# ViT tower on one core: the patch embedding turned around, with weight chunks stationary and loads of two image pairs

## The chip, the cores and the metric

The kernel runs on 1 core of one Trainium2 chip. The metric is the device time in microseconds (us) of one execution. Matrix work runs on TensorE (PE, its weight loads are PEld), elementwise work on VectorE (DVE), ScalarE (ACT) and GpSimd (POOL); SyncE (SP) issues most DMAs.

## The reference, cut to what matters

64 images of 3x224x224 are cut into 14x14 patches of 16x16 pixels. Each patch, 768 numbers, becomes a token of 128 numbers. Four transformer layers, an attention over distances, and a mixture of experts follow; the change does not touch them.

```python
patches = x.reshape(B, 3, GRID, P, GRID, P)
patches = patches.transpose(0, 2, 4, 1, 3, 5).reshape(B, NPATCH, 3 * P * P)
tok = patches @ conv_w + conv_b                      # (64, 196, 768) @ (768, 128)
h = jnp.concatenate([cls, tok], axis=1) + pos_embed
for i in range(DEPTH):                               # 4 layers: attention, MLP
    ...
```

## The kernel before, in words

All tensors are float32. The host lays x out as `[6 chunks, 128, 64*196]`: chunk c holds 128 of the 768 pixels of a patch, one per partition, and the columns run over the tokens of all images. The tokens of an image are worked in two halves of 98 (`P1` = 98), a pair of images is 4 such tiles or 392 columns, and there are 32 pairs (`PAIRS`).

The first stage, lines 65 to 161, is the patch embedding, a block of its own. It ends for all engines together, and the first layer (from line 163 on) starts behind it.

- SP (lines 83 to 104) loads the weights `wconv` once (line 85), then one pair after the other into `xt`, which has `NX` = 3 slots (line 88). A load of a pair is 128 partitions x 6 chunks x 392 columns, 1176 KB, in rows of 1568 bytes. A slot is loaded again once TensorE is through with its pair (`tok_ready`, lines 95 and 98). Behind the last load, line 102 writes the class rows of `h`.
- TensorE (lines 125 to 144): for each of the 4 tiles of a pair, 6 matmuls, one for each chunk, accumulate into `acc`. The stationary operand is 98 token columns of `xt`, and the moving one is the weight chunk, 128 columns (line 132). So each pair has 24 matmuls in the program and the result has tokens on partitions. In the trace each such matmul shows as two weight loads and two matmuls, 48 for a pair (1536 in all).
- DVE (lines 146 to 161) adds position and bias, `posb`, to the tokens in PSUM and writes them to `h`, two operations for a pair (line 159).
- ACT only issues four small loads of constants (lines 108 to 111). POOL makes the identity matrix `ident` and other constants (lines 113 to 123).

In the layers, each of which runs over the 32 pairs, some lines serve as measures. Line 707 has 2 matmuls for a pair and layer, 256 in the program's run, with 128x128 weights and 396 moving columns; line 652 has as many of the same shape. Line 698 transposes 99x128 four times for a pair and layer, 512 times in all, and line 609 transposes 128x99 through the identity, with 128 moving columns. Line 719 has matmuls with 99 columns of weights and 128 moving ones, as the embedding. Line 437 is an ACT copy of 128x396 out of PSUM.

```python
def embed(slot, b):
    for t in range(4):
        for c in range(CH):
            last = pe.matmul(acc[0:P1, b, t, :], xt[:, slot, c, t * P1:(t + 1) * P1], wconv[:, c, :],
                             start=(c == 0), stop=(c == CH - 1))
    last.then_inc(tok_ready, 1)
```

Of the kernel before, what the change touches and what calls it, by code (L numbers as in the profile page):

```python
# [9 lines left out]
def build(nc, A, out):  # L10
# [5 lines left out]
    ALU = mybir.AluOpType  # L16
    ACT = mybir.ActivationFunctionType
    AX = mybir.AxisListType

    IMAGES, NTOK, D = out.shape  # L20
# [5 lines left out]
    P1 = R - 1  # L26
    W = 2 * R
    W2 = 2 * W
    PAIRS = IMAGES // 2
    TILES = 2 * IMAGES  # L30
    CH = A["x"].shape[0]
# [7 lines left out]
    with top:  # L39
        def scope_tools(stack):  # L40
            def sb(name, shape, dt=f32):
                return stack.enter_context(nc.sbuf_tensor(name, shape, dt))

            def pb(name, shape, dt=f32):
                return stack.enter_context(nc.psum_tensor(name, shape, dt))

            def sem(name):
                return stack.enter_context(nc.semaphore(name))
            return sb, pb, sem

        sb, pb, sem = scope_tools(top)
        h = sb("h", [R, TILES, D])
        ident = sb("ident", [128, 128])
# [11 lines left out]
        with ExitStack() as st:  # L65
            sb, pb, sem = scope_tools(st)
            NX = 3
            xt = sb("xt", [128, NX, CH, 4 * P1])
            wconv = sb("wconv", [128, CH, D])
            pos = sb("pos", [P1, 2, D])  # L70
            convb = sb("convb", [P1, D])
            posb = sb("posb", [P1, 2, D])
            cls = sb("cls", [1, 2, D])
            clsrow = sb("clsrow", [1, D])
            acc = pb("acc", [128, 2, 4, D])

            x_in = [sem(f"x_in{i}") for i in range(NX)]
            w_in, consts_in, tok_ready, tok_taken = sem("w_in"), sem("consts_in"), sem("tok_ready"), sem("tok_taken")
            posb_ready, cls_ready, cls_out, ident_zero = sem("posb_ready"), sem("cls_ready"), sem("cls_out"), sem("ident_zero")

            block = st.enter_context(nc.Block())

            @block.sync
            def _(sp):
                sp.dma_start(wconv[:, :, :], A["conv_w"].rearrange("(c p) d -> p c d", p=128)).then_inc(w_in, 16)

                def load(pair, slot):
                    sp.dma_start(xt[:, slot, :, :], A["x"][:, :, bass.ds(pair * (4 * P1), 4 * P1)]
                                 .rearrange("c p n -> p c n")).then_inc(x_in[slot], 16)

                for i in range(NX):
                    load(i, i)
                with sp.Fori(0, PAIRS // NX - 1) as q:
                    for u in range(NX):
                        sp.wait_ge(tok_ready, q * NX + (u + 1))
                        load(q * NX + (NX + u), u)
                for i in range(PAIRS // NX * NX, PAIRS):
                    sp.wait_ge(tok_ready, i - NX + 1)
                    load(i, i % NX)

                sp.wait_ge(cls_ready, 1)
                sp.dma_start(h[P1:R, :, :], clsrow[0:1, :].rearrange("p (a d) -> p a d", a=1)
                             .to_broadcast([1, TILES, D])).then_inc(cls_out, 16)
                sp.wait_ge(cls_out, 16)

            @block.scalar
            def _(act):
                act.dma_start(pos[:, :, :], A["pos_embed"][0, 1:NTOK, :].rearrange("(t p) d -> p t d", p=P1)).then_inc(consts_in, 16)
                act.dma_start(convb[:, :], A["conv_b"].partition_broadcast(P1)).then_inc(consts_in, 16)
                act.dma_start(cls[:, 0, :], A["cls_token"][0]).then_inc(consts_in, 16)  # L110
                act.dma_start(cls[:, 1, :], A["pos_embed"][0, 0:1, :]).then_inc(consts_in, 16)

            @block.gpsimd
            def _(pool):
                pool.memset(ones[:, :], 1.0)
                pool.memset(ident[:, :], 0.0).then_inc(ident_zero, 1)
                pool.wait_ge(ident_zero, 1)
                pool.affine_select(out=ident[:, :], in_=ident[:, :], compare_op=ALU.not_equal, fill=1.0,
                                   base=0, pattern=[[-1, 128]], channel_multiplier=1)
                pool.memset(dup[:, :], 0.0).then_inc(dup_zero, 1)  # L120
                pool.wait_ge(dup_zero, 1)
                pool.affine_select(out=dup[:, :], in_=dup[:, :], compare_op=ALU.not_equal, fill=-3.0e38, base=-P1,
                                   pattern=[[0, 1]], channel_multiplier=1).then_inc(dup_ready, 1)

            @block.tensor
            def _(pe):
                pe.wait_ge(w_in, 16)

                def embed(slot, b):
                    for t in range(4):  # L130
                        for c in range(CH):
                            last = pe.matmul(acc[0:P1, b, t, :], xt[:, slot, c, t * P1:(t + 1) * P1], wconv[:, c, :],  # L132
                                             start=(c == 0), stop=(c == CH - 1))
                    last.then_inc(tok_ready, 1)

                for i in range(2):
                    pe.wait_ge(x_in[i], 16)
                    embed(i, i)
                with pe.Fori(0, (PAIRS - 2) // 6) as q:
                    for u in range(6):  # L140
                        slot = (u + 2) % NX
                        pe.wait_ge(x_in[slot], q * 32 + 16 * ((u + 2) // NX + 1))
                        pe.wait_ge(tok_taken, q * 6 + (u + 1))
                        embed(slot, u % 2)

            @block.vector
            def _(dve):
                dve.wait_ge(consts_in, 64)
                for t in range(2):
                    last = dve.tensor_tensor(posb[:, t, :], pos[:, t, :], convb[:, :], ALU.add)  # L150
                last.then_inc(posb_ready, 1)
                dve.tensor_tensor(clsrow[:, :], cls[:, 0, :], cls[:, 1, :], ALU.add).then_inc(cls_ready, 1)
                dve.wait_ge(posb_ready, 1)
                with dve.Fori(0, PAIRS // 2) as q:
                    for b in range(2):
                        dve.wait_ge(tok_ready, q * 2 + (b + 1))
                        dve.wait_ge(posb_ready, 1)
                        for im in range(2):
                            last = dve.tensor_tensor(h[0:P1, bass.ds(q * 8 + (4 * b + 2 * im), 2), :],
                                                     acc[0:P1, b, 2 * im:2 * im + 2, :], posb[:, :, :], ALU.add)  # L160
                        last.then_inc(tok_taken, 1)

        with ExitStack() as st:
            sb, pb, sem = scope_tools(st)
            f32r = mybir.dt.float32r
            COUPLES = HEADS // 2
            GROUPS = 2 * COUPLES
# [732 lines left out]
        sb, pb, sem = scope_tools(top)  # L900
        logits = sb("logits", [R, TILES, EXPERTS])
        with ExitStack() as st:
            sb, pb, sem = scope_tools(st)
# [16 lines left out]
            u = sb("r_u", [R, NU, 4, UW])  # L920
# [10 lines left out]
            g = sb("r_g", [R, 2, 4, D])  # L931
# [294 lines left out]
        sb, pb, sem = scope_tools(top)  # L1226
        index_all = sb("index_all", [128, E8, SL], i32)
        with ExitStack() as st:
            sb, pb, sem = scope_tools(st)
# [544 lines left out]
```

## Time and profile before

| | |
|---|---|
| median of 3 runs | 3526.24 us (3524.14 to 3540.95) |
| the profiled execution's own time | 3539.07 us |
| its span | 3537.3 us |
| mean granted TensorE clock in it | 0.901 of full speed |
| last operation of the first stage ends | 180.64 us from the span's start |
| busy: PE, DVE, POOL, ACT | 86%, 66%, 49%, 49% |

A row of a windows view has, for a stretch, the busy time of each engine with its instructions in brackets, then PEclk (the granted TensorE clock, 1.00 is 2.4 GHz and 0.50 is 1.2 GHz), the mean busy share of the 16 DMA engines, and GB/s. A timeline row has the start, the length of a merged run of instructions, engine, line, operation, output and input, the count, and in brackets the idle time before it and what ended it. Busy times of matmuls have modelled ends.

### The profile page before, as it was taken

The page shows a single profiled execution, that of the slowest core. Times are in us where ns is not written, and L with a number is a line of the kernel's source. Part 1 is how long each engine was busy: PE and PEld are TensorE (multiplying, and loading weights), DVE is VectorE, ACT ScalarE, POOL GpSimd, SP SyncE. Part 2 cuts the span into 40 slices and gives each one's busy share as a digit, 9 for nine tenths or more (in the row PEclk, how much of TensorE's full clock was granted, in tenths as well). Part 3 has the DMA queues.
Part 4 walks back from the last instruction along what each step waited for, and adds up shares of the span by engine and source line. Part 5 has one row for each costly group of instructions (what it writes and reads, how often), then busy time and mean ns, then how long its engine had stood idle before and what let it go on. Part 6 is the DMA issues. An engine that isn't in the chain of part 4 may idle for free. (4 is left out here: it accounts for less than half of the span.)

```text
span 3537.3 us, 91933 instructions
## 1 busy us (share of the span) xinstructions
PE 3032.6 (86%) x28678; PEld 2221.0 (63%) x28678; DVE 2324.2 (66%) x6213; ACT 1742.4 (49%) x3264; POOL 1749.4 (49%) x1982
## 2 busy tenths in 40 slices
PE   8969999887999998879999887999998767782685
PEld 8946666665666665746666575666666556672453
DVE  1137777685677776847777694677777789986200
ACT  0027777632577774337777532677764333340221
POOL 0055555265455543555555255455534566671677
PEclk9959999997799999969999996899999977885797
DMA  6633333201233330033333202333330001111233
GB/s 231 213 59 87 84 84 86 62 1 29 71 85 87 86 88 12 1 68 87 84 85 88 45 0 42 72 87 87 85 77 1 2 19 37 37 46 15 47 60 40
DMA packets 222735, 227.41 MB, mean 64 GB/s; under 512 B 54137, under 2 KB 220495, under 8 KB 222543
## 3 DMA queue, kind: packets, MB, share of 16 engines
q1 hardware_dynamic: 210952, 216.20, 25.3%
q0 software_dynamic: 11264, 8.66, 1.8%
q8 instruction: 100, 1.64, 0.2%
q14 instruction: 93, 0.75, 0.1%
q10 hardware_dynamic: 326, 0.15, 0.0%
HBM read 49.98 MB, written 17.51 MB: 19 GB/s over the span
## 5 line engine op out<-in xcount | busy, mean ns | idle before, releaser
L794 DVE TENSOR_REDUCE negmax<-ps 99x4 f32<-99x792 f32 x1024 | 1005.6, 982 | 323.1 <-PE ps L565 317.2
L425 ACT ACTIVATE probs<-ps 99x792 f32<-99x792 f32 x1024 | 847.4, 828 | 318.8 <-PE ps L548 289.6
L548 PE MATMUL ps<-Q,K 49*99 49x198 f32 x4096 | 447.6, 297 | 56.1 <-ACT probs L425 56.0
L581 PE MATMUL ps<-probs,V 99*32 99x198 f32 (+1 forms) x8192 | 461.3, 343 | 3.7 <-ACT probs L425 3.7
L565 PE MATMUL ps<-K,Q 48*99 48x198 f32 x4096 | 386.1, 268 | 26.7 <-DVE negmax L794 18.2
L548 PEld LDWEIGHTS ps<-Q,K 49*99 49x99 f32 x4096 | 262.4, 165 | 221.9 <-ACT probs L425 85.5
L371 POOL CAST hi<-xqk 128x396 fp32r<-128x396 f32 x256 | 131.4, 513 | 537.3 <-ACT xqk L444 521.9
L565 PEld LDWEIGHTS ps<-K,Q 48*99 48x99 f32 x4096 | 276.7, 170 | 42.8 <-DVE negmax L794 31.0
L581 PEld LDWEIGHTS ps<-probs,V 99*32 99x32 f32 (+1 forms) x8192 | 218.0, 111 | 102.0 <-ACT probs L425 4.4
L373 POOL TENSOR_TENSOR lo<-xqk,hi 128x396 fp32r<-128x396 f32 x256 | 266.2, 1040 | 20.5
L652 PE MATMUL ps<-yT,wqkv 128*128 128x396 f32 x512 | 264.4, 601 | 10.5 <-ACT xqk L444 5.8
L719 PEld LDWEIGHTS ps<-wfc,hid 128*99 128x99 f32 x2048 | 237.7, 166 | 38.3 <-issue 20.6
L719 PE MATMUL ps<-wfc,hid 128*99 128x128 f32 x2048 | 243.8, 273 | 0.0
L872 DVE TENSOR_SCALAR z<-h,mv,rstd 99x128 f32 (+1 forms) x512 | 237.0, 526 | 1.8 <-issue 0.9
L707 PE MATMUL ps<-zT,wfc 128*128 128x396 f32 x512 | 202.5, 519 | 0.0
L381 POOL TENSOR_TENSOR var<-mv,eps_t 99x4 f32<-99x4 f32 x128 | 25.5, 199 | 354.5 <-DVE mv L862 354.5
L444 ACT ACTIVATE xqk<-ps,bqkv 128x396 f32<-128x396 f32 x256 | 150.7, 589 | 83.9 <-PE ps L652 83.9
L502 ACT ACTIVATE hid<-ps,bfc 128x396 f32<-128x396 f32 x256 | 137.3, 587 | 111.0 <-PE ps L707 111.0
L823 DVE TENSOR_TENSOR h<-ps,h 99x256 f32 (+1 forms) x256 | 108.7, 424 | 121.3 <-PE ps L635 121.3
L342 POOL TENSOR_TENSOR rstd<-mv,eps_t 99x4 f32<-99x4 f32 x128 | 25.8, 201 | 326.9 <-DVE mv L756 326.9
L609 PE MATMUL ps<-ident,oU 128*99 128x128 f32 x1024 | 177.8, 297 | 1.2 <-ACT oU L460 1.2
L132 PE MATMUL acc<-wconv,xt 128*98 128x128 f32 x1536 | 170.1, 275 | 9.6 <-DMA xt<-in_x 9.6
(234 smaller groups left out, 5647.3 us busy)
## 6 DMA issues: line engine op xcount, KB each, us to landing
Q<-hi SPq DMA_DIRECT2D x512, 99.0 KB, 3.4
K<-hi SPq DMA_DIRECT2D x512, 99.0 KB, 3.5
xt<-in_x SPq DMA_DIRECT2D x32, 1176.0 KB, 5.3
Q<-lo SPq DMA_DIRECT2D x256, 99.0 KB, 3.5
K<-lo SPq DMA_DIRECT2D x256, 99.0 KB, 3.5
out_dram<-h SPq DMA_DIRECT2D x64, 98.0 KB
table<-r_g SPq DMA_DIRECT2D x64, 98.0 KB
Q<-mT SPq DMA_DIRECT2D x256, 6.2 KB
```

The lines of the kernel that those rows point to most:

```text
L132: last = pe.matmul(acc[0:P1, b, t, :], xt[:, slot, c, t * P1:(t + 1) * P1], wconv[:, c, :], start=(c == 0), stop=(c == CH - 1))
L373: pool.tensor_tensor(lo[:, i, :], xqk[:, i, :], hi[:, i, :].bitcast(f32), ALU.subtract).then_inc(parts_ready, 1)
L425: act.activation(probs[:, 2 * g:2 * g + 2, :], ps[0:R, 0:2, 0:2 * W], ACT.Exp, scale=SCALE).then_inc(probs_ready, 1)
L548: last = pe.matmul(ps[0:R, o, t * W:(t + 1) * W], K[rows, b, c, im * W + t * R:im * W + (t + 1) * R], Q[rows, b, c, im * W:(im + 1) * W], ...
L565: last = pe.matmul(ps[0:R, 2 + o, t * W:(t + 1) * W], Q[rows, b1, c, im * W + t * R:im * W + (t + 1) * R], K[rows, b1, c, im * W:(im + 1) ...
L581: last = pe.matmul(ps[32 * i:32 * i + 32, 4, c * W:(c + 1) * W], V[0:rows_k, bv, im * 2 + tk, hd, :], probs[0:rows_k, im * HEADS + hd, tk ...
L609: last = pe.transpose(ps[0:R, 6, (2 * t + c) * 128:(2 * t + c + 1) * 128], oU[:, c * W + t * R:c * W + (t + 1) * R], ident[:, :])
L652: pe.matmul(ps[:, 5, 0:W2], wqkv[:, i * D:(i + 1) * D], yT[:, :], start=True, stop=True).then_inc(qk_ps, 1)
L707: last = pe.matmul(ps[:, 2 + 2 * b + c, 0:W2], wfc1[:, c * D:(c + 1) * D], zT[:, b, :], start=True, stop=True)
L719: last = pe.matmul(ps[0:R, 6 + b, t * D:(t + 1) * D], hid[:, b, c, t * R:(t + 1) * R], wfc2[:, c, :], start=(c == 0), stop=(c == 1))
L794: dve.tensor_reduce(negmax[:, im, :, :, c].rearrange("p t o -> p o t"), ps[0:R, 2:4, 0:2 * W].rearrange("p o (t c) -> p o t c", t=2), AX.X ...
L872: last = dve.tensor_scalar(z[:, b, t, :], h[:, bass.ds(p * 4 + t, 1), :].rearrange("p a d -> p (a d)"), mv2[:, b, t, 0:1], rstd2[:, b, t:t ...
```

## The change

The embedding's operands change places. The weight chunk (128x128) becomes the stationary operand and the 392 tokens of a pair the moving one: 6 matmuls of the program for a pair, with the features on partitions. ACT copies the result from PSUM to `tokT` in SBUF, TensorE transposes it back in 4 pieces through the identity into a second PSUM tensor `tok`, and DVE adds `posb` from there as before. TensorE does the transposes of a pair behind the matmuls of the next one. A load brings two pairs, 16 loads instead of 32, in rows of 3136 bytes, with 3 slots still. A slot is free once both of its pairs are through the matmuls (`acc_ready`). The loops of SP and TensorE are written out. Behind the stage nothing is changed.

```diff
             NX = 3
-            xt = sb("xt", [128, NX, CH, 4 * P1])
+            GROUPS = PAIRS // 2
+            xt = sb("xt", [128, NX, CH, 8 * P1])
...
-            acc = pb("acc", [128, 2, 4, D])
+            tokT = sb("tokT", [128, 2, 4 * P1])
+            acc = pb("acc", [128, 2, 512])
+            tok = pb("tok", [128, 2, 4, D])
...
-                def load(pair, slot):
-                    sp.dma_start(xt[:, slot, :, :], A["x"][:, :, bass.ds(pair * (4 * P1), 4 * P1)]
+                def load(g, slot):
+                    sp.dma_start(xt[:, slot, :, :], A["x"][:, :, bass.ds(g * (8 * P1), 8 * P1)]
                                  .rearrange("c p n -> p c n")).then_inc(x_in[slot], 16)
 
                 for i in range(NX):
                     load(i, i)
-                with sp.Fori(0, PAIRS // NX - 1) as q:
-                    for u in range(NX):
-                        sp.wait_ge(tok_ready, q * NX + (u + 1))
-                        load(q * NX + (NX + u), u)
-                for i in range(PAIRS // NX * NX, PAIRS):
-                    sp.wait_ge(tok_ready, i - NX + 1)
+                for i in range(NX, GROUPS):
+                    sp.wait_ge(acc_ready, 2 * (i - NX) + 2)
                     load(i, i % NX)
...
+                for i in range(PAIRS):
+                    act.wait_ge(acc_ready, i + 1)
+                    if i >= 2:
+                        act.wait_ge(tok_ready, i - 1)
+                    act.activation(tokT[:, i % 2, :], acc[:, i % 2, 0:4 * P1], ACT.Copy).then_inc(tokT_ready, 1)
...
-                def embed(slot, b):
+                def embed(i):
+
+                    half = i % 2
+                    if i % 2 == 0:
+                        pe.wait_ge(x_in[i // 2 % NX], 16 * (i // 2 // NX + 1))
+                    if i >= 2:
+                        pe.wait_ge(tokT_ready, i - 1)
+                    for c in range(CH):
+                        last = pe.matmul(acc[:, i % 2, 0:4 * P1], wconv[:, c, :], xt[:, i // 2 % NX, c, half * 4 * P1:(half + 1) * 4 * P1],
+                                         start=(c == 0), stop=(c == CH - 1))
+                    last.then_inc(acc_ready, 1)
+
+                def turn(i):
+                    pe.wait_ge(tokT_ready, i + 1)
+                    if i >= 2:
+                        pe.wait_ge(tok_taken, i - 1)
                     for t in range(4):
-                        for c in range(CH):
-                            last = pe.matmul(acc[0:P1, b, t, :], xt[:, slot, c, t * P1:(t + 1) * P1], wconv[:, c, :],
-                                             start=(c == 0), stop=(c == CH - 1))
+                        last = pe.transpose(tok[0:P1, i % 2, t, :], tokT[:, i % 2, t * P1:(t + 1) * P1], ident[:, :])
                     last.then_inc(tok_ready, 1)
...
-                with pe.Fori(0, (PAIRS - 2) // 6) as q:
...
+                pe.wait_ge(ident_zero, 2)
+                for i in range(PAIRS):
+                    embed(i)
+                    if i >= 1:
+                        turn(i - 1)
+                turn(PAIRS - 1)
...
-                                                     acc[0:P1, b, 2 * im:2 * im + 2, :], posb[:, :, :], ALU.add)
+                                                     tok[0:P1, b, 2 * im:2 * im + 2, :], posb[:, :, :], ALU.add)
```

## Rows read from the trace of the kernel before

**Rows 1.** The page: the span in 40 equal slices, about 88 us each.
```profile
PE   8969999887999998879999887999998767782685
...
PEclk9959999997799999969999996899999977885797
DMA  6633333201233330033333202333330001111233
```

**Rows 2.** Windows view: the first stage, and what is behind it.
```profile
0.00:180.65 180.65, 170.12 (x1536) 169.94 (x1536) 24.85 (x67) 0.00 (x0) 1.05 (x9) 1.00 0.64 217
180.65:3537.30 3356.65, 2862.46 (x27142) 2051.11 (x27142) 2299.39 (x6146) 1742.36 (x3264) 1748.31 (x1973) 0.90 0.25 56
```

**Rows 3.** Groups by line, 0 to 180.7 us: count, busy us, mean ns, idle before.
```profile
L132 PE MATMUL acc<-wconv,xt 128*98 128x128 f32 x1536 | 170.1, 275 | 9.6 <-DMA xt<-in_x 9.6
L132 PEld LDWEIGHTS acc<-wconv,xt 128*98 128x98 f32 x1536 | 169.9, 167 | 9.6 <-issue 9.6
L159 DVE TENSOR_TENSOR h<-acc,posb 98x256 f32 x64 | 24.2, 419 | 147.6 <-PE acc L132 147.6
```

**Rows 4.** Timeline, ends of the first stage: first and last pairs, first load of layer one.
```profile
9.61 30.61 PE L132 MATMUL acc<-wconv,xt 128*98 128x128 f32 x258 [9.61 <-DMA xt<-in_x]
17.45 0.76 DVE L159 TENSOR_TENSOR h<-acc,posb 98x256 f32 x2 [8.55 <-PE acc L132]
22.69 0.75 DVE L159 TENSOR_TENSOR h<-acc,posb 98x256 f32 x2 [4.48 <-PE acc L132]
...
164.04 0.38 SPq L88 DMA_DIRECT2D xt<-in_x  x1
164.47 0.67 SPq L102 DMA_DIRECT2D h<-clsrow  x1
179.89 0.75 DVE L159 TENSOR_TENSOR h<-acc,posb 98x256 f32 x2 [4.48 <-PE acc L132]
181.21 0.37 SPq L278 DMA_DIRECT2D wqkv_raw<-in_qkv_w  x1
```

**Rows 5.** Windows view of the start of the stage.
```profile
4.00:6.00 2.00, 0.00 (x0) 0.00 (x0) 0.00 (x0) 0.00 (x0) 0.00 (x0) 1.00 0.68 199
6.00:8.00 2.00, 0.00 (x0) 0.00 (x0) 0.00 (x0) 0.00 (x0) 0.00 (x0) 1.00 1.06 395
8.00:10.00 2.00, 0.39 (x2) 0.42 (x3) 0.68 (x3) 0.00 (x0) 0.00 (x0) 1.00 1.06 394
12.00:14.00 2.00, 2.00 (x12) 2.00 (x11) 0.00 (x0) 0.00 (x0) 0.00 (x0) 1.00 1.06 380
14.00:16.00 2.00, 2.00 (x19) 2.00 (x19) 0.00 (x0) 0.00 (x0) 0.00 (x0) 1.00 0.30 111
```

**Rows 6.** Line 88, loads issued from 1.3 to 3 us, then those of the whole stage.
```profile
L88 SPq DMA_DIRECT2D xt<-in_x x3: 530/554/1529, 1.3 to 2.5; - x3
DMA to landing us min/median/max: 8.1/10.7/13.2
...
DMA to landing us min/median/max: 5.1/5.3/13.2
```

**Rows 7.** Timeline in the layers: 396 moving columns, and transposes, at either clock.
```profile
204.25 1.69 PE L652 MATMUL ps<-yT,wqkv 128*128 128x396 f32 x2 [0.59 <-ACT yT L437]
254.29 1.18 PE L609 MATMUL ps<-ident,oU 128*99 128x128 f32 x4
...
1203.69 0.68 PE L609 MATMUL ps<-ident,oU 128*99 128x128 f32 x4
1204.30 0.43 PE L548 MATMUL ps<-Q,K 49*99 49x198 f32 x4
...
1401.55 1.52 PE L707 MATMUL ps<-zT,wfc 128*128 128x396 f32 x4
1402.91 1.91 PE L719 MATMUL ps<-wfc,hid 128*99 128x128 f32 x16
```

**Rows 8.** By line, ns min/median/max (652: 204 to 209 us; others: whole run).
```profile
L652 PE MATMUL ps<-yT,wqkv x4: 864/945/1026, 204.2 to 207.4; 128*128 128x396 f32 x4
L707 PE MATMUL ps<-zT,wfc x512: 496/496/914, 716.0 to 2808.7; 128*128 128x396 f32 x171
L698 PE MATMUL ps<-ident,z x512: 246/248/428, 713.0 to 2804.5; 99*128 99x99 f32 x171
L609 PE MATMUL ps<-ident,oU x1024: 272/273/536, 254.3 to 2673.6; 128*99 128x128 f32 x171
L437 ACT ACTIVATE yT<-ps x128: 473/482/502, 203.7 to 2620.4; 128x396 f32<-128x396 f32 x128
```

**Rows 9.** Windows of 4 us: clock at half with PE full.
```profile
900.00:904.00 4.00, 4.00 (x34) 2.04 (x32) 1.76 (x4) 1.85 (x4) 1.56 (x2) 0.50 0.13 17
```

**Rows 10.** Windows of 1 us in the stage behind the layers, where the clock falls.
```profile
2912.00:2913.00 1.00, 0.04 (x1) 0.04 (x1) 1.00 (x4) 0.31 (x1) 0.91 (x1) 1.00 0.17 44
2914.00:2915.00 1.00, 0.21 (x1) 0.22 (x2) 1.00 (x4) 1.00 (x4) 0.60 (x1) 1.00 0.40 101
2916.00:2917.00 1.00, 1.00 (x5) 0.88 (x4) 1.00 (x2) 0.00 (x0) 1.00 (x1) 0.50 0.00 0
```

**Rows 11.** Windows of 80 us at the start of each of the four layers.
```profile
184.90:264.90 80.00, 54.37 (x311) 33.46 (x312) 29.53 (x84) 22.03 (x37) 43.47 (x47) 0.53 0.32 58
847.10:927.10 80.00, 62.21 (x350) 38.09 (x350) 31.72 (x86) 24.68 (x41) 40.89 (x48) 0.51 0.34 62
1505.80:1585.80 80.00, 61.78 (x430) 38.34 (x430) 36.42 (x95) 29.21 (x48) 42.42 (x50) 0.62 0.37 68
2157.80:2237.80 80.00, 62.19 (x350) 38.18 (x349) 31.80 (x87) 24.59 (x41) 40.89 (x48) 0.51 0.34 62
```

More of the change, by code:

```diff
@@ L74, in build @@
             clsrow = sb("clsrow", [1, D])
-            acc = pb("acc", [128, 2, 4, D])
+            tokT = sb("tokT", [128, 2, 4 * P1])
+            acc = pb("acc", [128, 2, 512])
+            tok = pb("tok", [128, 2, 4, D])
             x_in = [sem(f"x_in{i}") for i in range(NX)]
             w_in, consts_in, tok_ready, tok_taken = sem("w_in"), sem("consts_in"), sem("tok_ready"), sem("tok_taken")
+            acc_ready, tokT_ready = sem("acc_ready"), sem("tokT_ready")
             posb_ready, cls_ready, cls_out, ident_zero = sem("posb_ready"), sem("cls_ready"), sem("cls_out"), sem("ident_zero")
@@ L118, in _ @@
                 pool.affine_select(out=ident[:, :], in_=ident[:, :], compare_op=ALU.not_equal, fill=1.0,
-                                   base=0, pattern=[[-1, 128]], channel_multiplier=1)
+                                   base=0, pattern=[[-1, 128]], channel_multiplier=1).then_inc(ident_zero, 1)
                 pool.memset(dup[:, :], 0.0).then_inc(dup_zero, 1)
@@ L127, in _ @@
                 pe.wait_ge(w_in, 16)
-                def embed(slot, b):
+                def embed(i):
[12 more added lines that the diff above has]
+                        pe.wait_ge(tok_taken, i - 1)
                     for t in range(4):
-                        for c in range(CH):
-                            last = pe.matmul(acc[0:P1, b, t, :], xt[:, slot, c, t * P1:(t + 1) * P1], wconv[:, c, :],
-                                             start=(c == 0), stop=(c == CH - 1))
+                        last = pe.transpose(tok[0:P1, i % 2, t, :], tokT[:, i % 2, t * P1:(t + 1) * P1], ident[:, :])
                     last.then_inc(tok_ready, 1)
-                for i in range(2):
-                    pe.wait_ge(x_in[i], 16)
-                    embed(i, i)
-                with pe.Fori(0, (PAIRS - 2) // 6) as q:
[L140 to L144, printed above, removed]
+                pe.wait_ge(ident_zero, 2)
[4 more added lines that the diff above has]
+                turn(PAIRS - 1)
             @block.vector
```

## The prediction

> **What bounds the kernel now.** I read the page's slices first [rows 1]. TensorE is the busiest engine nearly everywhere, but the change touches only the first stage, the first two slices, where the DMA digits are at their highest, 6 and 6. So the question is how long that stage lasts and what ends it. It lasts to 180.64 us, and what is behind it takes 3356.65 us [rows 2]. Layer one loads its first weights at 181.21 us, behind the stage's last DVE operation (179.89 plus 0.75) [rows 4]: nothing of the layers runs ahead, so what the stage gives, the span gets.
>
> In the stage, the groups by line show 1536 matmuls, busy for 170.1 us. Their only idle time is the first 9.6 us, until the first pair has landed, and DVE waits 147.6 us for them [rows 3]. TensorE sets the pace. From one pair's DVE operation to the next are 22.69 - 17.45 = 5.24 us [rows 4], 109 ns for each of the 48 traced matmuls. Two cycles of 2.4 GHz for each of 128 moving columns are 106.7 ns; 2.4 ns more belong to an instruction. The weight load hides.
>
> DMA is not the bound: 217 GB/s on average [rows 2], against 380 to 395 while the first loads are in flight together [rows 5]. These, issued at 1.3, about 1.9 and 2.5 us, land after 8.1, 10.7 and 13.2 us [rows 6], at about 9.4, 12.6 and 15.7 us: 3.1 us for each pair (1.20 MB). That is a floor for the pace, below the 5.24.
>
> **The change part by part.** *Matmuls.* This term decides all, and the pitfall is how a matmul is counted. Per pair, 24 matmuls of the program with 128 moving columns (3072 columns) become 6 with 392 (2352 columns): the work falls by 23%, since the columns moved are now 98 tokens a tile and no longer 128 features. Line 707 has 256 matmuls in the program's run and 512 in the trace [rows 8]: a wide float32 matmul counts twice as the old one does (768 in the program, 1536 in the trace). So 12 traced ones a pair. Their spacing: on line 707, four of 396 columns start within 1402.91 - 1401.55 = 1.36 us [rows 7], 0.340 each, with one start-up in it; two cycles a column plus 2.4 ns give 332 ns for 396 and 329 for 392. 12 x 0.329 = 3.95 us, upper bound 12 x 0.340 = 4.08.
>
> *Transposes.* Line 698 has 512 in the program and 512 in the trace [rows 8]: a transpose counts once. Four a pair with 128 moving columns, the shape of line 609 and of the old matmuls: 4 x 0.109 = 0.44 us. On line 609 the four take 1204.30 - 1203.69 = 0.61 us to the next instruction [rows 7], the seams to other shapes included. Upper bound 0.61; lower, 0.44. I take 0.44 and 0.04 for the two seams a pair, near what line 707's start-up costs (0.340 against 0.332, times 4, is 0.03). Per pair 3.95 + 0.44 + 0.04 = 4.43 us, between 4.39 and 4.69, instead of 5.24.
>
> *The copy by ACT.* 0.48 us for 128x396 [rows 8], 32 times, on an engine idle in the stage [rows 2]. It hides: the transposes of a pair stand behind the next pair's matmuls (3.95 us), and acc has two buffers. Its cover is gone only at the last pair. The new waits of TensorE (copy done, `tok` taken) have what is queued behind them, the next pair's matmuls, but are met 3 us early by copy and DVE (0.76 us a pair). DVE's waits for TensorE keep their place.
>
> *Loads.* A group of two pairs takes 6.2 us by the landings above, 8.4 with the way of a lone load in front (5.3 from issue to landing, of which 3.1 are transfer [rows 6]). TensorE needs 8.9 a group, and a load goes out two groups before its use. So loads stay hidden; longer rows are worth nothing here. The price is at the start: the first group lands when the first two loads did, at 12.6 us instead of 9.4, 3.2 us lost. SP's queue: the class rows (line 102) go out behind the last load, some 25 us before the end, and took 7.0 us; hidden. The written-out loops leave 320 matmuls and transposes in TensorE's program, against 384 before; I cost that at nothing, at most a stall of a few us at the start.
>
> *The sum.* The first matmuls run at half clock: 12 traced from 12 to 14 us, 19 from 14 to 16 [rows 5]; the first pair took 17.45 - 9.61 - 0.2 = 7.6 us instead of 5.2. The same 2.3 us are paid again. Tail behind the last matmul: 0.2 drain, 0.5 copy, 0.1 hand-over, 0.6 transposes, 0.9 DVE with its wait, 2.3 us, of which 0.9 are in the pairs' sum: 1.4. Start 12.6 + 32 x 4.43 (141.8) + 2.3 + 1.4 = 158.1 us, for 180.6: 22.5 us gone. Against the profiled execution, 3539.1 becomes 3516.6; that one is 12.8 above the median of the runs. Against the median, 3526.2 becomes 3503.7. With the bounds (4.39 to 4.69 a pair) 1.3 us less to 8.3 us more.
>
> *Behind the stage.* TensorE's clock is at half at each layer's start; over the first 80 us it averages 0.53, 0.51, 0.62 and 0.51 [rows 11]. A mean of 0.62 is 19 us at full clock, 0.51 is 2. The moment falls differently from layer to layer, and may do so once all shifts by 22 us: 17 us at the other clock are worth up to 8.5 us either way, a layer. The three runs of before lie 17 us apart.
>
> **The rivals.** *1. The layers give part back.* If one layer's clock rises a notch later, or the transposes cost 0.61 us, some 6 to 9 us of the 22.5 go: about 3511 us, inside half a percent. For: rows 11. Against: the shift can as well bring it forward.
>
> *2. The clock (slower).* The embedding would run at half clock for long. Line 652 at half clock: two instructions in 1.69 us, the last 1.03 of it [rows 7, 8], so one every 0.66; transposes 0.21 each ((1.18 - 0.54)/3 [rows 7, 8]). A pair costs 12 x 0.66 + 4 x 0.21 = 8.8 us, the stage ends at 12.6 + 281.6 + 1.4 = 295.6 us, and the time is 3641 us. It decides early: the stage has (180.6 - 16.3)/32 = 5.13 us a pair, 0.70 over 4.43, and a pair at half clock costs 4.4 more, so 16% of the pairs at half clock make the kernel slower. For: at 900 us the clock is 0.50 with PE busy 4.00 of 4 us [rows 9]. Against: the old stage, fed as densely, rose by 16 us and stayed at 1.00 [rows 2, 5], and where the clock fell, PE had been busy 0.04 and 0.21 of a microsecond [rows 10], which dense work has nowhere. The Trainium skill (TensorE: Matmul & The Clock Gate, section Part 4: PE-mode transpose) has it that transposes do not count as busy work for the clock the way matmuls do, which speaks against this change. They are 0.44 of 4.43 us.
>
> *3. Wide matmuls are cheap per column, and DMA becomes the bound.* If a wide one cost half of what line 707 shows, a pair would need 2.4 us, less than its 3.1 us of transfer: 15 x 6.2 = 93 us from the first group's landing, 7 for the last group, end at 112.6, and 3458 us. The Trainium skill (the same page, section Back-to-back issue gap) has 131 ns for 512 columns and 81 ns for 128 in a stream with weight loads; as an estimate from these, a wide one costs 0.4 of the price a column. The trace has 0.340 us for 396 and 0.109 for 128, the same price a column, and I give it little.
>
> *4. Loads are late.* If a load got its slot only when the group before it was through, a group would cost 8.4 + 8.9 = 17.3 us and the stage 281 us: slower too, 3626 us. Three slots, of which two are in flight or full, speak against it.
>
> *5. The change doesn't do what it says,* the wide instruction being split into pieces of 128 columns, for instance: 5.2 us a pair or more with transposes, 3530 to 3540 us. Line 707 shows no such split.
>
> **How the numbers follow.** Chances: forecast 0.66, rival 1 0.24, rival 2 0.04, rival 3 0.03, rivals 4 and 5 0.03. The forecast's own range is 3503.7 with 1.3 + 8.5 below and half as much above until rival 1 takes over; a layer can take 8.5 more on top of dearer seams: 3491 to 3523, with some 0.8 of all in it. A measurement of this kernel tells 0.5%, 17.6 us, from no change: the line is at 3508.6, only 5 us above the forecast. Faster by more: the forecast's most and rival 3, 0.66. Within it: rival 1 and the rest, 0.29. Slower: rivals 2, 4 and 5, 0.05.
>
> **What the changed profile would show.** Right: 384 traced matmuls of 128x392 in the stage, spaced by 0.329 us; 128 traced transposes; a pace of 4.43 us a pair from DVE operation to DVE operation; TensorE's first matmul at 12.6 us; no wait of it for xt behind the first; DMA at some 0.7 with pauses; the last DVE operation ending near 158 us and 3357 us behind it, give or take 9. Wrong: PEclk under 1.00 behind 20 us (rival 2); waits for xt (3, 4); spacing under 0.3 or above 0.34; a time behind the stage that differs by more than 9 us (1).

## The result and the profile after

Twelve runs of the changed kernel gave a median of 3520.03 us (3514.23 to 3532.52); twelve of the kernel before, on the same chip, 3541.26 (3524.14 to 3550.65). The ratio is 0.9948, interval 0.993 to 0.9966: about 18 us faster, between 12 and 25. Of the three runs shown before the prediction (median 3526.2), two are the lowest of those twelve. The profiled execution of the changed kernel took 3524.95 us with a span of 3523.1, so against the profiled one of before (3539.1) it is 14.1 us faster.

The windows view of the changed kernel: the first stage and all behind it; then, as in [rows 11], 80 us from the start of each layer; then the 40 us that end where each layer's MLP begins. Columns: window, its length, busy us (count) on PE, PE weight load, DVE, ACT, POOL, then PEclk, DMA share, GB/s.
```profile
0.00:156.35 156.35, 142.62 (x512) 85.89 (x512) 24.83 (x67) 17.19 (x33) 1.05 (x9) 1.00 0.67 251
156.35:3523.10 3366.75, 2870.08 (x27142) 2052.13 (x27142) 2299.73 (x6147) 1739.39 (x3264) 1748.71 (x1973) 0.89 0.25 56
159.50:239.50 80.00, 53.36 (x352) 33.07 (x353) 32.69 (x90) 24.69 (x42) 47.00 (x50) 0.59 0.28 64
818.30:898.30 80.00, 61.95 (x430) 38.47 (x430) 36.49 (x95) 29.17 (x48) 42.43 (x50) 0.62 0.31 68
1473.60:1553.60 80.00, 60.85 (x340) 37.47 (x340) 31.63 (x87) 24.01 (x39) 40.09 (x48) 0.51 0.28 62
2146.10:2226.10 80.00, 61.97 (x430) 38.51 (x430) 36.62 (x96) 29.17 (x48) 42.45 (x50) 0.62 0.30 68
644.50:684.50 40.00, 27.91 (x326) 18.14 (x318) 19.33 (x49) 18.56 (x32) 2.08 (x4) 0.88 0.07 16
1301.90:1341.90 40.00, 29.62 (x269) 18.70 (x267) 16.02 (x44) 15.95 (x28) 2.15 (x4) 0.68 0.07 15
1972.30:2012.30 40.00, 31.43 (x222) 18.93 (x220) 12.39 (x38) 13.47 (x23) 2.10 (x4) 0.50 0.07 15
2629.70:2669.70 40.00, 29.65 (x268) 18.66 (x266) 15.98 (x44) 15.99 (x28) 2.08 (x4) 0.68 0.01 2
```
Against [rows 2] the stage is 180.65 - 156.35 = 24.3 us shorter, and what is behind it 3366.75 - 3356.65 = 10.1 us longer, with the same 27142 matmuls and with TensorE's busy time up by 7.6 us at a mean clock of 0.89 for 0.90. The two make the 14.2 us between the spans. The loss is not at the layers' starts, where [rows 11] made one look: their clocks (0.59, 0.62, 0.51, 0.62) are better in sum than before. It is at the layers' ends, which the prediction did not treat: 0.88, 0.68, 0.50, 0.68.

The groups by line of the changed kernel, 0 to 170 us, laid out as [rows 3]:
```profile
L143 PE MATMUL acc<-xt,wconv 128*128 128x392 f32 x384 | 133.3, 498 | 12.7 <-DMA xt<-in_x 12.7
L175 DVE TENSOR_TENSOR h<-tok,posb 98x256 f32 x64 | 24.2, 419 | 123.5 <-PE tok L152 123.4
L152 PE MATMUL tok<-ident,tokT 128*98 128x128 f32 x128 | 19.2, 273 | 0.2 <-ACT tokT L117 0.2
L117 ACT ACTIVATE tokT<-acc 128x392 f32<-128x392 f32 x32 | 15.9, 497 | 135.0 <-PE acc L143 135.0
```
384 wide matmuls and 128 transposes, as counted. TensorE waits 12.7 us for the first group and 0.2 us for ACT, no more: the new copy is hidden in all pairs but the last.

The timeline of the changed kernel: two weight loads of its first pair, the beat of two pairs, the end of the stage, and three operations of ACT in layer two:
```profile
13.46 0.34 PEld L143 LDWEIGHTS acc<-xt,wconv 128*128 128x128 f32 x1 [0.32 <-issue]
14.11 0.34 PEld L143 LDWEIGHTS acc<-xt,wconv 128*128 128x128 f32 x1 [0.32 <-issue]
...
26.76 0.60 PE L152 MATMUL tok<-ident,tokT 128*98 128x128 f32 x4
26.96 0.50 ACT L117 ACTIVATE tokT<-acc 128x392 f32<-128x392 f32 x1 [3.89 <-PE acc L143]
27.20 4.12 PE L143 MATMUL acc<-xt,wconv 128*128 128x392 f32 x12
27.52 0.76 DVE L175 TENSOR_TENSOR h<-tok,posb 98x256 f32 x2 [3.63 <-PE tok L152]
31.91 0.76 DVE L175 TENSOR_TENSOR h<-tok,posb 98x256 f32 x2 [3.63 <-PE tok L152]
...
154.80 1.55 DVE L175 TENSOR_TENSOR h<-tok,posb 98x256 f32 x4 [3.64 <-PE tok L152]
156.93 0.38 SPq L294 DMA_DIRECT2D wqkv_raw<-in_qkv_w  x1
...
1056.07 0.83 ACT L441 ACTIVATE probs<-ps 99x792 f32<-99x792 f32 x1
...
1070.37 0.82 ACT L441 ACTIVATE probs<-ps 99x792 f32<-99x792 f32 x1
1071.72 0.32 ACT L447 ACTIVATE mT<-ps 8x198 fp32r<-8x198 f32 x1 [0.52 <-PE ps L612]
...
1113.73 0.83 ACT L441 ACTIVATE probs<-ps 99x792 f32<-99x792 f32 x1
```
A pair is 31.91 - 27.52 = 4.39 us: 0.44 from the first transpose to the first wide matmul (27.20 - 26.76), and twelve spaced by 0.329 ((4.12 - 0.50) / 11) from there. The Trainium skill (TensorE: Matmul & The Clock Gate, section Part 4: PE-mode transpose) says that the full clock doesn't engage in transpose mode; here a stage with 128 transposes among 384 matmuls kept 1.00. In the first 3 us of matmuls the clock column can't be trusted: it shows 1.00 [rows 5], but the weight loads of the first pair come 14.11 - 13.46 = 0.65 us apart, twice the later 0.329, the pace of half clock. The last rows of the fence matter below: a turn of the layers' loop over four pairs takes 1113.73 - 1056.07 = 57.66 us.

### The profile page after: what moved, and what is told of

Read it like the earlier page. It is cut to its first block and busy times, and to the rows that moved or that the text cites. A ratio compares the mean times of both kernels' runs of the same rounds, so it can differ in the third digit from the quotient of the medians.

```text
span 3523.1 us, 89830 instructions
## 1 busy us (share of the span) xinstructions
PE 3012.7 (86%) x27654; PEld 2138.0 (61%) x27654; DVE 2324.6 (66%) x6213; ACT 1756.6 (50%) x3297; POOL 1749.8 (50%) x1982
## 5 line engine op out<-in xcount | busy, mean ns | idle before, releaser
L597 PE MATMUL ps<-probs,V 99*32 99x198 f32 (+1 forms) x8192 | 468.9, 348 | 3.7 <-ACT probs L441 3.7
L625 PEld LDWEIGHTS ps<-ident,oU 128*99 128x99 f32 x1024 | 124.7, 171 | 84.3 <-issue 82.6
```

The costliest lines, as they stand in the source:

```text
L597: last = pe.matmul(ps[32 * i:32 * i + 32, 4, c * W:(c + 1) * W], V[0:rows_k, bv, im * 2 + tk, hd, :], probs[0:rows_k, im * HEADS + hd, tk ...
L625: last = pe.transpose(ps[0:R, 6, (2 * t + c) * 128:(2 * t + c + 1) * 128], oU[:, c * W + t * R:c * W + (t + 1) * R], ident[:, :])
```

## The experiments

The first theory (A): the 10 us behind the stage are a matter of the moments at which the clock changes, set by when the stage ends. The rival (B): something in the new programs costs time in the layers wherever the stage ends.

**Fill the gained time with useless matmuls.** Behind TensorE's last `turn`:
```diff
                 turn(PAIRS - 1)
+                for _ in range(37):
+                    pe.matmul(acc[:, 0, 0:4 * P1], wconv[:, 0, :], xt[:, 0, 0, 0:4 * P1], start=True, stop=True)
```


> The changed kernel, with 37 wide matmuls of no use (392 columns, 74 in the trace, 24.3 us) behind the last transposes of the embedding, so that the stage ends near 180.9 us as before. Theory A (the gain is the stage's alone, and the 10 us that the rest took longer in the profile is the luck of the clock's moments): the time is that of the kernel before, within 0.2%. Theory B (the change itself makes the layers dearer, by about 10 us): 10 us above the kernel before. In both the filler is spaced by 0.329 us.

Median 3551.96 us, ratio to the kernel before 1.003 (1.0008 to 1.0053), about 10 us slower. The groups by line show the filler:
```profile
L162 PE MATMUL acc<-xt,wconv 128*128 128x392 f32 x74 | 24.5, 492 | 0.0
```
Layer one's weights are loaded at 181.6 us, as before (181.21 [rows 4]), and the loss is still there. So it does not hang on when the stage ends: A falls in this form.

**The loads alone, and the order alone.** The kernel before with loads of two pairs (xt and each DMA widened to `8 * P1`, TensorE waiting every second pair), and the changed kernel with loads of one pair, of which the main lines are:
```diff
-            xt = sb("xt", [128, NX, CH, 8 * P1])
+            xt = sb("xt", [128, NX, CH, 4 * P1])
...
-                for i in range(NX, GROUPS):
-                    sp.wait_ge(acc_ready, 2 * (i - NX) + 2)
+                for i in range(NX, PAIRS):
+                    sp.wait_ge(acc_ready, i - NX + 1)
...
```


> The kernel before, with loads of two pairs alone (16 loads, 3 slots); the matmuls as before. Both theories: the first matmul at 12.7 instead of 9.6 us, the pace of 5.24 us a pair untouched, the stage ends near 183.8 us, 3.1 us later; time 0.1% above the kernel before, not to be told from it by the time, but by the profile.

> The changed kernel, with loads of one pair (32 loads, 3 slots). First matmul at 9.5 us, 4.39 us a pair, the stage ends near 153.2 us; a load has 8.8 us for its 5.3. Theory A: 27.5 us under the kernel before (0.9922), within the 8 us that the layers scatter. Theory B: 17 us under it.

The loads alone: stage end 184.4 us, first matmul at 12.7, pace 5.24; ratio 0.9988 (0.9967 to 1.0009). The pace stays, and the start costs 3 us, as forecast. The order alone: first matmul at 9.6 us, pace 4.39, stage end 153.4, so 27 us off the stage; ratio 0.9974 (0.9952 to 0.9995), so only some 9 us off the time. The other 18 went behind the stage.

**The order, with the first load cut.** The kernel above, chunks 0 and 1 of the first pair ahead of the rest:
```diff
+                for k0, k1, landed in ((0, 2, w_in), (2, CH, x_in[0])):
+                    sp.dma_start(xt[:, 0, k0:k1, :], A["x"][k0:k1, :, 0:4 * P1].rearrange("c p n -> p c n")).then_inc(landed, 16)
...
```


> As e3, with the first pair's load cut in two (chunks 0 and 1, then 2 to 5), and the matmuls of chunks 0 and 1 started as soon as the weights and the first piece have landed. First matmul at about 6.2 us instead of 9.5; its four traced matmuls take 2.6 us at half clock, so the stage ends near 150.5 us. Theory A: 30 us under the kernel before (0.9915), give or take 8.

First matmul at 7.7 us, not 6.2. The weights had landed by 5.0 us (issued at 0.81, 4.2 us on the way); the piece of 392 KB, issued at 1.32, took 6.3 us. Why it took so long is not shown. Stage end 151.4; ratio 0.9955 (0.9937 to 0.9974). The start gains 2 us of stage.

**Leave out copy and transposes.** ACT's 32 copies and TensorE's 128 transposes go, and DVE adds to the untransposed tokens (the output is then not the reference's):

> The changed kernel without the copy by ACT and without the transposes: DVE adds the constants to the first columns of the untransposed result, so the tokens are left untransposed. The price of the transposes alone: a pair at 12 x 0.329 = 3.95 us instead of 4.39, the stage ends near 156.3 - 32 x 0.44 - 1.2 = 141 us; the start stays at 12.7 us. If the copy or the hand-over to ACT cost TensorE anything beyond the 0.44, the pace falls by more than 0.44.

3501.33 us in one run; pace 3.95 us a pair, last addition ending at 142.5. So the transposes with their seams cost 0.44 us a pair, 14 in all. In this kernel, whose ACT has no copies, four pairs in the layers took 57.59 us, as in the kernel before.

**Both kernels once more.**

> The kernel before, unchanged, for a second profile of it. Theory A: stage end at 180.6 us within 0.2 us, while the four layers' attention parts (518 to 525 us in the first profile) scatter by up to 10 us each, along with the length of the stretches at half clock. Theory B: layers as in the first profile within 2 us each.

> The changed kernel, unchanged, for a second profile. The first had attention parts of 517, 524, 537 and 524 us. Theory A: stage end at 156.3 us, the parts scatter anew and another layer is the long one, or none. Theory B: the third layer is the long one again, at 537 us.

3524.27 and 3524.13 us. The windows that end where each layer's MLP begins, and the timeline of ACT in layer two, of the kernel before in this run:
```profile
671.70:711.70 40.00, 27.87 (x327) 18.10 (x319) 19.38 (x49) 18.60 (x32) 2.11 (x4) 0.88 0.07 16
1323.60:1363.60 40.00, 27.88 (x326) 18.12 (x318) 19.40 (x49) 18.62 (x32) 2.10 (x4) 0.88 0.07 16
1975.90:2015.90 40.00, 27.88 (x323) 18.17 (x315) 19.26 (x49) 18.43 (x32) 2.15 (x4) 0.88 0.07 16
2627.80:2667.80 40.00, 27.92 (x326) 18.16 (x314) 19.23 (x49) 18.49 (x32) 2.07 (x4) 0.88 0.01 2
```
```profile
1083.04 0.83 ACT L425 ACTIVATE probs<-ps 99x792 f32<-99x792 f32 x1
...
1140.62 0.83 ACT L425 ACTIVATE probs<-ps 99x792 f32<-99x792 f32 x1
```
Here are 0.88 four times, and 57.58 us a turn where the changed kernel has 57.66. From a layer's first matmul to its MLP, its attention part, all four layers of this run took 518.1 to 518.3 us. The profiled run of the changed kernel had 516.5, 523.6, 537.2 and 523.5, in the order of its clocks of 0.88, 0.68, 0.50 and 0.68. The MLPs, 133.2 to 134.4 us in either kernel, take no part, nor does what follows the last layer's attention part (853.4 to 855.1 us in four profiled runs of the two kernels). So there are two things to follow: 0.08 us a turn, in a loop of 24 turns only 2 us, and the clock at the layers' ends.

**Keep the clock up with useless matmuls.** 40 at each layer's start, behind its wait for the MLP before it, and 16 in the first bodies, ahead of its loop (not shown):
```diff
+                    for _ in range(40):
+                        pe.matmul(ps[:, 2, 0:128], ident[:, :], ident[:, :], start=True, stop=True)
                     pe.wait_ge(raw_in, (l + 1) * RAW)
...
```


> The changed kernel with small matmuls of no use (identity by identity, 128 columns): 40 at each layer's start, where TensorE waits for weights, and 16 in each of the first bodies that only normalise and project. If the half-clock stretch at each layer's start (61 to 78 us) is there because TensorE waits, it shrinks or goes, and the layer starts get shorter: up to 15 us a layer, 60 us in all. If the fillers only add their own time: 8.7 us a layer start hidden under the wait for weights, and 3.5 us in each of about four bodies on top, 50 us slower in all.

The half-clock spells at the starts fell from 61 to 78 us to 27 to 31, and the mean clock rose to 0.912. But the time was 3572.82 us, ratio 1.0079 (1.0045 to 1.0113): the filler stands in TensorE's way, attention parts of 527 to 536 us, and 141 to 142 from an MLP's start to the next layer's first real matmul. A better clock isn't a better time.

**ACT's program.** The changed kernel writes ACT's 32 copies out in a row, which moves ACT's loop over the layers to a later place in its program. Theory C: this costs ACT something at one place of each turn, and what the tail of each layer (its last pairs, behind the loop) loses to the clock follows. First the kernel before with 32 tiny copies (98x4) of ACT beside the stage, which hold up nobody:
```diff
+                for i in range(PAIRS):
+                    act.wait_ge(consts_in, 64)
+                    if i >= 2:
+                        act.wait_ge(tok_ready, i - 1)
+                    act.activation(pad[:, 4 * i:4 * i + 4], convb[:, 4 * i:4 * i + 4], ACT.Copy)
```
and the changed kernel with its copies in a loop, behind two written out, with the same work in the stage:
```diff
-                for i in range(PAIRS):
-                    act.wait_ge(acc_ready, i + 1)
...
+                with act.Fori(0, PAIRS // 2 - 1) as q:
+                    for b in range(2):
+                        act.wait_ge(acc_ready, q * 2 + (b + 3))
+                        act.wait_ge(tok_ready, q * 2 + (b + 1))
+                        copy_out(b)
```


> The kernel before, with 32 small copies of no use (98x4, each with the waits of the changed kernel's copies) written out in ACT's program ahead of the layers, so that this program is as long as the changed kernel's. In profiles so far, every kernel with the 32 written-out copies (the changed one twice, e1, e3, e4) needs 57.67 us for four pairs in the layers' loop, where the kernels without them (before twice, e2, e5) need 57.59: 0.08 us, lost ahead of one small ACT copy (mT), for each of the 24 turns of the loop, and its layers never end at 518.2 us, the value of the kernel before in the layer starts with the shorter half-clock stretch. Theory C (the give-back is the longer ACT program): this kernel shows 57.67 us too, its stage still ends at 180.8, and its median lies 5 to 12 us above that of the kernel before. Theory A (luck alone): as the kernel before within 4 us.

> The changed kernel with ACT's 32 copies in a loop (two written out, then 15 turns of two), so that ACT's program is nearly as short as before. Stage end at 156.3 us as in the changed kernel. Theory C: if the stall depends on where the loop of the layers lies in ACT's program, four pairs are back at 57.59 us, layers of 518.2 us appear again, and the median is 24 us under the kernel before and 5 to 12 under the changed kernel. It may also fall on another place and stall there. Theory A: as the changed kernel, e11.

> The changed kernel once more, timed on the same chip as e9, e10 and e12: 3520 to 3526 us, 15 to 21 us under the kernel before; four pairs in 57.67 us.

> e4 (loads of one pair, the first one cut in two) with ACT's copies in a loop as in e10. Stage end at 151.3 us. Theory C: 29 us under the kernel before, 5 under e10, if the loop's pace is 57.59 us. Theory A: 29 us too, but then e4 should have had that already, which had 17.

The kernel before with tiny copies: median 3550.64 us, ratio 1.0036 (1.0012 to 1.0059), 13 us slower, with nothing added that TensorE or DVE wait for (its stage ended at 182.3 us, that of the unchanged kernel at 180.6 and 181.9 in two profiles). Its timeline of ACT, and its windows at the layers' ends:
```profile
431.91 0.83 ACT L431 ACTIVATE probs<-ps 99x792 f32<-99x792 f32 x1
...
489.61 0.83 ACT L431 ACTIVATE probs<-ps 99x792 f32<-99x792 f32 x1
```
```profile
678.00:718.00 40.00, 29.65 (x267) 18.75 (x267) 15.83 (x44) 15.80 (x27) 2.11 (x4) 0.68 0.08 16
1344.60:1384.60 40.00, 31.46 (x222) 18.96 (x220) 12.38 (x38) 13.48 (x23) 2.08 (x4) 0.50 0.07 15
```
57.70 us a turn, and tails at 0.68 and 0.50: the marks of the changed kernel, made from the kernel before by ACT's program alone. The other way round, the changed kernel with a loop for its copies:
```profile
409.87 0.83 ACT L446 ACTIVATE probs<-ps 99x792 f32<-99x792 f32 x1
...
424.17 0.82 ACT L446 ACTIVATE probs<-ps 99x792 f32<-99x792 f32 x1
425.44 0.33 ACT L452 ACTIVATE mT<-ps 8x198 fp32r<-8x198 f32 x1 [0.44 <-PE ps L617]
...
467.44 0.83 ACT L446 ACTIVATE probs<-ps 99x792 f32<-99x792 f32 x1
```
57.57 us a turn. The same three operations as in the changed kernel's timeline above tell the place: from the last `probs` to `mT` are 425.44 - 424.17 = 1.27 us here and 1071.72 - 1070.37 = 1.35 there, and up to that `probs` both took 14.30. TensorE's operation that feeds `mT` starts 0.82 us behind the last `probs` in both, yet ACT stands idle for 0.44 us ahead of the copy here and 0.52 there. The copy starts 0.08 us late once a turn, and the whole turn is as much longer.

The times: the loop version 3517.93 us, ratio 0.9954 (0.9928 to 0.9981); the changed kernel on the same chip 3529.1, 0.9972 (0.9942 to 1.0002); the loop version with loads of one pair and the first one cut 3515.81, 0.9937 (0.991 to 0.9964), the lowest median of all, about 22 us under the kernel before. By their times alone the loop version is not told from the changed kernel: the two intervals here overlap, and in the first comparison the changed kernel had 0.9948. What tells them apart is the turn.

**How many copies.** The kernel before with 8, 16, 24 and 48 tiny copies instead of 32:

> The kernel before with 8 small ACT copies of no use written out ahead of the layers (0 copies: 57.59 us for four pairs in the layers' loop; 32 copies: 57.68). If place in the program decides: 57.59 or 57.68, either. If length decides: 57.59 or a little above.

> As e13 with 16 copies. Place: 57.59 or 57.68, in no order with the count. Length: between 57.59 and 57.68, not below e13.

> As e13 with 24 copies. Place: 57.59 or 57.68. Length: between 57.6 and 57.68, not below e14.

> As e13 with 48 copies. Place: it may be back at 57.59. Length: 57.68 or more.

One run each: 3563.55, 3536.06, 3534.01 and 3551.05 us, too few to judge by. The turns judge: 57.70 us with 8 (1093.20 to 1150.90), but 57.6 with 16, 24 and 48. ACT's timeline with 8 copies, then with 48:
```profile
1093.20 0.83 ACT L431 ACTIVATE probs<-ps 99x792 f32<-99x792 f32 x1
...
1150.90 0.83 ACT L431 ACTIVATE probs<-ps 99x792 f32<-99x792 f32 x1
```
```profile
1096.01 0.83 ACT L431 ACTIVATE probs<-ps 99x792 f32<-99x792 f32 x1
...
1153.62 0.83 ACT L431 ACTIVATE probs<-ps 99x792 f32<-99x792 f32 x1
```
So it isn't the length: more copies can cost less. What is left is where in the program the loop lies, argued from one profile for each count. With 8, another copy of the turn is late than with 32: not `mT` but `oU`, about 15 us further on.

All timed kernels together, with what the stage brought against the profiled 180.64 us of before [rows 4], what the ratio says of 3541 us, and the difference, which went behind the stage:

| kernel | a turn, us | stage | time | behind it |
|---|---|---|---|---|
| changed | 57.67 | -24.3 | -18.4 | +6 |
| changed, timed again | 57.68 | -23.0 | -10 | +13 |
| filled | 57.7 | 0 | +10.6 | +11 |
| order alone | 57.69 | -27.2 | -9 | +18 |
| order, first load cut | 57.7 | -29.3 | -16 | +13 |
| before, 32 tiny copies | 57.69 | +1.6 | +13 | +11 |
| changed, ACT in a loop | 57.58 | -22.7 | -16 | +6 |
| first load cut, ACT in a loop | 57.60 | -27.6 | -22 | +5 |
| before, loads of two pairs | 57.60 | +3.7 | -4 | -8 |

Each time is uncertain by 6 to 11 us. The six with the late copy lose 12 us behind the stage in the mean, the three without it 1. Two of those three still lost 5 and 6, which is inside their error.

The timelines say where they come from. From the first `probs` of a layer's last pair to its MLP they have either 23.1 to 23.6 us or 27.9 to 29.8, never a value between: more where the clock falls well ahead of the end. In the eight profiled runs with the late copy (the version with filler in the layers left out), 23 of 32 layers have the long tail; in the nine without it (those of the kernel before and the version without copy and transposes among them), 10 of 36.

Measured from one pair earlier, the long tails are of two kinds. The short ones take 37.1 us in the mean (clock 0.88 in the last 40 us), the long ones 42.2 (0.68), and five of them 49.3 (0.50, as in the changed kernel's layer three). All five are in runs with the late copy. So a long tail costs 5 or 12 us. Per run that makes (18 x 5.1 + 5 x 12.2)/8 = 19 us with the late copy and 10 x 5.1/9 = 6 without, 13 us more; the turns themselves add 2. The attention parts of a run's four layers, added up, took 2104.0 us in the mean with the late copy and 2089.5 without: 14.5 us.

Layers that began alike can be compared. The half-clock spell at a layer's start varies from run to run. Among layers two to four, nine without the late copy began with 61.4 us of it: all nine had the short tail and took 518.1 to 518.3 us. Seven with the late copy began with the same 61.4 us: all seven had the long tail and took 523.5 to 524.0. Where the spell was 64.9 us, all five without the late copy took 524.9 to 525.1, and of five with it four had the longest tail and took 532.2 to 532.6.

## Why the prediction was right or wrong

**The stage came out within 2 us of the forecast.** Wide matmuls count twice and are spaced by 0.329 us (0.329 forecast), transposes with their seams cost 0.44 a pair (0.48), a pair 4.39 (4.43, its lower bound), the first matmul starts at 12.7 (12.6), the stage ends at 156.35 (158.1), 24.3 us gained for 22.5. The copy and the loads are hidden. Rivals 2 to 5 are out: PEclk 1.00 and the full-clock pace in all pairs but the first, waits for xt 12.7 us and no more, and the wide instruction whole. The Trainium skill's rule for a stream with weight loads (TensorE: Matmul & The Clock Gate, section Back-to-back issue gap), which stood behind rival 3, is not borne out by these float32 matmuls: 0.329 us for 392 columns and 0.109 for 128 are one price a column.

**Behind the stage: the step that failed in mechanism.** It was put at nothing, give or take one layer's start, and "written-out loops" at "nothing, at most a stall of a few us at the start". The profiles showed 10.1 us, the medians of all runs 3 (21.2 gained of the stage's 24.3), the ratios 6 and 13. That line counted TensorE's program, which got shorter, and never ACT's, which got 32 copies longer. It should have been costed: a loop behind the written-out part runs 24 turns, and a late 0.08 us in each is 2 us by itself. A larger loss went with that small one: 2.9 long tails a run instead of 1.1, worth 13 us. The kernel before with tiny copies (13 us slower, 57.70 us a turn, tails at 0.68 and 0.50) and the loop version (57.57) show that the late copy comes and goes with ACT's program. The tiny copies show it of the whole time too. That the 0.08 us, half a microsecond a layer, make the clock fall earlier in the tail is argued, from the counts and from the layers that began alike. The late copy isn't the only thing that makes a long tail: the loop version, free of it, had two.

**Rival 1** was near in size (6 to 9 us given back, "about 3511") by luck, and wrong in mechanism: it looked for the loss at the layers' starts, from [rows 11], and for an accident. The starts were no worse: 69.9 us at half clock in the mean of the eight profiled runs with the late copy, 70.6 in the nine without. The mark that I had set, "a time behind the stage that differs by more than 9 us", came out at 10.1.

**The level: the larger part of the miss in the number.** 3503.7 was counted from the median of three runs, 3526.2. Twelve runs of the same kernel had 3541.26, and its profiled one 3539.1. So of the 16.3 us between forecast and result, 15.0 are the baseline by these medians (10 by that of 35 runs, 3536.25); the gain itself was put at 22.5 us and came to 21.2 by the medians and 18.4 by the ratio. That the median of the first three was low could have been suspected from its own profile, 12.8 us above; I took the median for the better of the two. The result, 3520.0, lies in the range, near its end. The range is a little wider than its terms: 3503.7 less 1.3 and 8.5 is 3493.9, not 3491, and 8.3 and 8.5 above it is 3520.5, not 3523.

## What to carry to other kernels

Turning the operands so that fewer columns move pays by the column count, less what the transposes cost (here 3.95 + 0.44 us a pair for 5.24), and the whole stage's gain could be read to 2 us from the beat of one pair. But a written-out loop shifts all that follows on that engine. A short loop ahead of a hot one was free of the late copy here, but so were 16, 24 and 48 copies written out, so shortness is no guarantee: compare the time of one turn of the hot loop, before and after, to a hundredth of a microsecond. Take the baseline from as many runs as the effect needs; where single runs lie 17 us apart, three don't give a level for a gain of 20.

## What was unexpected in the hardware

The place of a loop in ACT's program costs: with 8 or 32 copies ahead of it a turn is 0.08 to 0.1 us longer, with 0, 16, 24 or 48 it isn't. The Trainium skill (Advanced Engine Details and Errata, section ISA Cache) lists an instruction cache of only two lines, of 256 instructions each; a loop that comes to lie across one more boundary would fit this pattern. No run here reads that cache, so it stays a guess.

The runs of one unchanged kernel fall in steps. Of 35 of the kernel before on one chip, 14 lie from 3523.7 to 3527.7 us at a mean clock of 0.905 to 0.908, none up to 3533, 4 to 3536.3 at about 0.902, 8 from 3538.2 to 3543.4 at 0.900, and 9 from 3550.0 to 3557.9 at 0.893 to 0.898. On another chip 35 runs have the steps near 3534, 3542 and 3556 us, but only one run below 3529: the share of the lowest step differs, and with it the median (3541.8 there, 3536.3 here). The profiles show what a step can be: a layer or two in which the clock changed at another moment, so that an attention part takes 525 us instead of 518.
